# Wider row transfers, x by four tiles, own x from another queue, and bias additions on two engines, in a graph convolution on eight cores

### What is the reference?

```python
# x: (8192, 256) f32, adj: (8192, 8192) f32, W: (256, 256), b: (256,)
h = jnp.maximum(_layernorm(x, axis=-1), 0.0)
deg = adj.sum(axis=1)
dis = (deg + 1e-08) ** (-0.5)
a_norm = dis[:, None] * adj * dis[None, :]
out = x + (a_norm @ h) @ W.T + b
```

### What does the change do?

Row transfers are a whole tile (4 MB) for tiles 0 to 8, half a tile for tiles 9 to 23, a third for 24 to 42, and half again from 43; the last tile ends in five small transfers instead of a third cut in three. The row area becomes one run of 8208 numbers per partition that is divided three ways; early transfers also use chunk slots that no chunk holds yet (20 to 35 until tile 9, 32 to 35 until tile 24), and the two late extra slots become four chunk slots wide. x of the other tiles comes by four tiles into two slots, instead of by two into four. Own x of the last two quarters is issued from ScalarE's queue, later than before. VectorE adds the bias for two of the four quarters. The sum over a tile's partial sums reads only as many columns as there are.

```diff
-THIRDS = (2736, 2736, 2720)
-END_WIDTHS = (512, 512, 336)
-PIECE = THIRDS[0] // 2
-ROW_SLOTS = 6
+ROW_FLOATS = 8208
+AT_FLOATS = 1024
+THIRDS, HALF_ROWS = (2736, 2736, 2720), (4096, 4096)
+ROW_THIRDS = ((0, 2736), (2736, 2736), (5472, 2736))
+ROW_HALVES = ((0, 4096), (4096, 4096))
+WHOLE_UNTIL, EARLY_UNTIL, LATE_WIDE_FROM = 9, 24, 43
+EARLY_AT = {("early", 0, 0): range(32, 36), ("early", 1, 0): range(20, 28), ("early", 2, 0): range(28, 36)}
+EARLY_WHOLES = (("early", 1, 0), ("early", 2, 0))
+WIDE = 4
+END_WIDTHS = (512, 512, 512, 352, 160)
 for _n in range(OTHERS):
-    _widths = [_w // 2 for _w in THIRDS for _ in range(2)]
+    _spans = (N,) if _n < WHOLE_UNTIL else THIRDS if EARLY_UNTIL <= _n < LATE_WIDE_FROM else HALF_ROWS
+    _widths = [_w // 2 for _w in _spans for _ in range(2)]
     if _n == OTHERS - 1:
-        _widths[4:] = [_w for _w in END_WIDTHS for _ in range(2)]
+        _widths[2:] = [_w for _w in END_WIDTHS for _ in range(2)]
...
+ROW_SLOT = (ring(0, WHOLE_UNTIL, [(MIDDLE, 0, N), *EARLY_WHOLES])
+            + ring(WHOLE_UNTIL, EARLY_UNTIL, [(MIDDLE, *half) for half in ROW_HALVES] + [(EARLY, 0, 0)])
+            + ring(EARLY_UNTIL, LATE_WIDE_FROM, [(MIDDLE, *third) for third in ROW_THIRDS]))
+ROW_SLOT += ring(LATE_WIDE_FROM, OTHERS - 1, [(WIDE_ROWS, i, 0) for i in range(WIDE_SLOTS)] + [(MIDDLE, *half) for half in ROW_HALVES])
...
-GROUP = 2
+GROUP = 4
-GROUP_SLOTS = 4
+GROUP_SLOTS = 2
-FIRST_STATS = (-1, 0.35, 0.7, 1.05)
-FIRST_NORMS = (-0.9, 0.68, 1.02, 1.4)
+FIRST_STATS = (-1, 0.35)
+FIRST_NORMS = (-0.9, 0.68)
...
-OWN_X_AHEAD = (4, 4, 2.5, 2.5)
+OWN_X_AHEAD = (4, 4, 1.6, 1.6)
+OWN_X_FROM_ACT = 2
...
-    + [(OWN_X_STEP[b], 3, "own_x", b) for b in range(QUARTERS)]
+    + [(OWN_X_STEP[b], 3, "own_x", b) for b in range(OWN_X_FROM_ACT)]
...
+    + [(OWN_X_STEP[b], 4, "own_x", b) for b in range(OWN_X_FROM_ACT, QUARTERS)]
...
-    + [(ADD_STEP[i], 5, "bias", a) for i, a in enumerate(FINAL_QUARTERS)])
+    + [(ADD_STEP[i], 5, "bias", a) for i, a in enumerate(FINAL_QUARTERS) if i % 2 == 0])
...
-        row_sb = sb("row_sb", [T, ROW_SLOTS, PIECE])
+        row_sb = sb("row_sb", [T, ROW_FLOATS])
...
+            def load_own_x(b):
+                own = slice(b % 2 * QUARTER_TILES, (b % 2 + 1) * QUARTER_TILES)
+                before = range((b - 2) * QUARTER_TILES, (b - 1) * QUARTER_TILES)
+                act.wait_ge(products_done, max(LAST_OF_TILE["own", m] for m in before) + 1)
+                act.dma_start(hd_own[:, own, :], x_own[b]).then_inc(own_x_loaded[b], 16)
...
             dve.wait_ge(dis_own_ready, len(PARTS))
+            for a in FINAL_QUARTERS[1::2]:
+                dve.wait_ge(b_loaded, 16)
+                dve.wait_ge(x_back_loaded[a], 16)
+                nc.vector.tensor_tensor(x_back[a], x_back[a], b_spread, ALU.add).then_inc(xb_dve_ready, 1)
             for i, a in enumerate(FINAL_QUARTERS):
-                dve.wait_ge(xb_ready, i + 1)
+                if i % 2 == 0:
+                    dve.wait_ge(xb_ready, i // 2 + 1)
+                else:
+                    dve.wait_ge(xb_dve_ready, i // 2 + 1)
```

More of the change, by code:

```diff
@@ L31 @@
 OWN_PAIRS = OWN_TILES // 2
-THIRDS = (2736, 2736, 2720)
-THIRD_FIRST = (0, 2736, 5472)
-END_WIDTHS = (512, 512, 336)
-PIECE = THIRDS[0] // 2
-ROW_SLOTS = 6
+ROW_FLOATS = 8208
[6 more added lines that the diff above has]
+EARLY_WHOLES = (("early", 1, 0), ("early", 2, 0))
+WIDE_SLOTS = 2
+WIDE = 4
+END_WIDTHS = (512, 512, 512, 352, 160)
 LOADS, LOADS_OF, LOAD_STEP = [], [], []
@@ L56, with ring, shares_floats @@
 END_FROM = len(LOADS) - 2 * len(END_WIDTHS)
[L59 to L71, removed]
+ROWS_AT = [T * (N * LOADS[2 * p][0] + LOADS[2 * p][1]) for p in range(len(LOADS) // 2)]
+def ring(first_tile, before_tile, slots):
+    return [slots[i % len(slots)] for i in range((min(LOADS_OF[before_tile][0], END_FROM) - LOADS_OF[first_tile][0]) // 2)]
+EARLY, MIDDLE, WIDE_ROWS = "early", "row", "wide"
+ROW_SLOT = (ring(0, WHOLE_UNTIL, [(MIDDLE, 0, N), *EARLY_WHOLES])
+            + ring(WHOLE_UNTIL, EARLY_UNTIL, [(MIDDLE, *half) for half in ROW_HALVES] + [(EARLY, 0, 0)])
+            + ring(EARLY_UNTIL, LATE_WIDE_FROM, [(MIDDLE, *third) for third in ROW_THIRDS]))
+ROW_SLOT += ring(LATE_WIDE_FROM, OTHERS - 1, [(WIDE_ROWS, i, 0) for i in range(WIDE_SLOTS)] + [(MIDDLE, *half) for half in ROW_HALVES])
+ROW_SLOT += [(WIDE_ROWS, 0, 0), (WIDE_ROWS, 1, 0), (MIDDLE, 0, 4096), (MIDDLE, 4096, 4096)][len(ROW_SLOT[LOADS_OF[LATE_WIDE_FROM][0] // 2:]) % 4:][:1]
+ROW_SLOTS = sorted(set(ROW_SLOT))
+def shares_floats(a, b):
+    if a[0] != b[0]:
+        return False
+    if a[0] == MIDDLE:
+        return a[1] < b[1] + b[2] and b[1] < a[1] + a[2]
+    return a == b or a[0] == EARLY and not set(EARLY_AT[a]).isdisjoint(EARLY_AT[b])
+ROW_BEFORE = [max((b for b in range(p) if shares_floats(ROW_SLOT[b], ROW_SLOT[p])), default=None) for p in range(END_FROM // 2)]
+ROW_USE = [sum(ROW_SLOT[b] == ROW_SLOT[p] for b in range(p + 1)) for p in range(END_FROM // 2)]
+assert len(ROW_SLOT) == END_FROM // 2
 SUM_SLOTS = 4
-MOST_SUMS = len(LOADS_OF[-1])
+MOST_SUMS = max(len(loads) for loads in LOADS_OF)
 SUMS_BEGIN = {LOADS_OF[n][e]: n - SUM_SLOTS + 1 for n in range(SUM_SLOTS, OTHERS) for e in range(2)}
@@ L211, in in_slots @@
     for i, _ in enumerate(last):
+        banned = {s for rows, slots in EARLY_AT.items() for s in slots if i < len(CHUNKS) and CHUNKS[i][0] < (
+            EARLY_UNTIL if rows == (EARLY, 0, 0) else WHOLE_UNTIL) + 0.5}
         if i == len(CHUNKS):
             for _ in range(WIDE_SLOTS):
-                first = min(range(AT_SLOTS - 2), key=lambda s: max(last[held[b]] for b in range(s, s + 3)))
-                wide.append([(s, None, held[s]) for s in range(first, first + 3)])
-                held.update({s: len(last) - 1 for s in range(first, first + 3)})
+                first = min(range(AT_SLOTS - WIDE + 1), key=lambda s: max(last[held[b]] for b in range(s, s + WIDE)))
+                wide.append([(s, None, held[s]) for s in range(first, first + WIDE)])
+                held.update({s: len(last) - 1 for s in range(first, first + WIDE)})
         if i in JOINED:
@@ L219, in in_slots @@
         elif i + 1 in JOINED:
-            take(min(range(AT_SLOTS - 1), key=lambda s: (max(free_at(s), free_at(s + 1)), s % 2)), i)
+            take(min((s for s in range(AT_SLOTS - 1) if not {s, s + 1} & banned),
+                     key=lambda s: (max(free_at(s), free_at(s + 1)), s % 2)), i)
         elif SUM_SLOT not in held and i >= first_in_sum_slot and last[i] < NEVER:
@@ L223, in in_slots @@
         else:
-            take(min((s for s in range(AT_SLOTS + 1) if s < AT_SLOTS or (s in held and last[i] < NEVER)), key=free_at), i)
+            take(min((s for s in range(AT_SLOTS + 1) if s not in banned and (s < AT_SLOTS or (s in held and last[i] < NEVER))),
+                     key=free_at), i)
     return out, wide
@@ L244 @@
 X_STEP = [X_TILES[i][0] - X_AHEAD for i in range(GROUPS)]
-FIRST_STATS = (-1, 0.35, 0.7, 1.05)
-FIRST_NORMS = (-0.9, 0.68, 1.02, 1.4)
+FIRST_STATS = (-1, 0.35)
+FIRST_NORMS = (-0.9, 0.68)
 STATS_STEP = [FIRST_STATS[i] if i < GROUP_SLOTS else X_TILES[i][0] - X_AHEAD + 1.0 for i in range(GROUPS)]
-NORM_STEP = [FIRST_NORMS[i] + 0.01 * j if i < GROUP_SLOTS else X_TILES[i][0] - X_AHEAD + 1.7 + 0.2 * j
+NORM_STEP = [FIRST_NORMS[i] + 0.01 * j + (0.3 * j if i else 0) if i < GROUP_SLOTS else X_TILES[i][0] - X_AHEAD + 1.7 + 0.4 * j
              for n in range(OTHERS) for i in range(GROUPS) for j in range(GROUP) if X_TILES[i][j] == n]
-OWN_X_AHEAD = (4, 4, 2.5, 2.5)
+OWN_X_AHEAD = (4, 4, 1.6, 1.6)
+OWN_X_FROM_ACT = 2
 OWN_X_STEP = [PART_ENDS[part_of(b * QUARTER_TILES)] - OWN_X_AHEAD[b] for b in range(QUARTERS)]
-OWN_STATS_STEP = [step + 1.0 for step in OWN_X_STEP]
-OWN_NORM_STEP = [OWN_X_STEP[m // QUARTER_TILES] + 1.5 + 0.1 * (m % QUARTER_TILES) for m in range(OWN_TILES)]
+OWN_STATS_STEP = [step + (1.0 if b < OWN_X_FROM_ACT else 0.75) for b, step in enumerate(OWN_X_STEP)]
+OWN_NORM_STEP = [OWN_STATS_STEP[m // QUARTER_TILES] + 0.5 + 0.1 * (m % QUARTER_TILES) for m in range(OWN_TILES)]
 EVICT_STEP = [44.5 + 0.1 * i for i in range(QUARTERS)]
@@ L296, in build_program @@
     nc = bass.Bass("TRN2", target_bir_lowering=False)
-    rows = nc.dram_tensor("rows", [OTHERS, len(THIRDS), T, 2 * PIECE], F32, kind="ExternalInput").ap()
+    rows = nc.dram_tensor("rows", [OTHERS * T * N], F32, kind="ExternalInput").ap()
     turned = nc.dram_tensor("turned", [len(CHUNKS), T, 2 * BANK], F32, kind="ExternalInput").ap()
@@ L338, in build_program @@
         b_sb = xs[:, (GROUPS - GROUP_SLOTS) % GROUP_SLOTS, 0, :]
+        b_spread = b_sb.rearrange("p (m f) -> p m f", m=1).to_broadcast([T, QUARTER_TILES, FD])
         def slot(at_slot):
@@ L360, in build_program @@
                for h in range(HALVES)]
-        row_loaded = [sem(f"row_loaded{s}") for s in range(ROW_SLOTS // 2 + WIDE_SLOTS)]
+        row_loaded = {s: sem(f"row_loaded_{s[0]}{s[1]}_{s[2]}") for s in ROW_SLOTS}
```

(52 more changed lines are left out.)

### What does the profiler show before the change?

How to read it: one execution, slowest core, us unless ns; L and a number is a source line. 1 busy time by engine, 2 the same in 40 slices (tenths; PEclk the granted TensorE clock), 3 DMA queues, 4 the chain that set the end, 5 groups by cost and what they waited for, 6 DMA issues and landing times.

```text
span 688.0 us, 6376 instructions; the slowest of 8 cores (666.4 to 688.0 us)
## 1 busy us (share of the span) xinstructions
PE 514.5 (75%) x1272; PEld 257.8 (37%) x1272; DVE 342.8 (50%) x488; ACT 242.0 (35%) x370; POOL 392.3 (57%) x385
## 2 busy tenths in 40 slices
PE   0567657654525597967767685799789999999997
PEld 0323213222212233422222232344335546566886
DVE  3745545432543364454444644655446554654655
ACT  2434334222212243333232323441233333444551
POOL 2643633778999955456665676628888574100005
PEclk9888898887866699988977898999989999999999
DMA  8999999999999999999999999999999999999996
GB/s 323 412 398 425 426 423 424 422 422 418 421 420 417 425 411 423 426 421 418 424 425 420 422 414 411 401 403 423 420 418 425 417 417 385 383 423 422 423 417 234
DMA packets 41222, 282.09 MB, mean 410 GB/s; under 512 B 4576, under 2 KB 4704, under 8 KB 18912
## 3 DMA queue, kind: packets, MB, share of 16 engines
q1 hardware_dynamic: 37584, 275.14, 96.4%
q10 hardware_dynamic: 3600, 6.56, 2.5%
HBM read 279.58 MB, written 2.10 MB: 409 GB/s over the span
## 4 chain that ended last, share of the span: by engine, by line
DMA 65%; PE 15%; DVE 8%; POOL 7%; issue 3%; ACT 1%; POOLq 1%; SPq 1%; ACTq 0%; DVEq 0%
DMA row_sb<-rows 49%; PE acc L538 15%; DVE sums L676 7%; DMA at<-rows 6%; POOL at_sum L795 6%; DMA at<-turned 5%; DMA at<-x_own 3%; DMA xs<-x_others 1%; POOLq L851 0%; ACT row_sb L608 0%; POOL at L801 0%; DVE xs L701 0%; POOL dis_own L822 0%; ACT hd_own L638 0%; ACTq L456 0%
## 5 line engine op out<-in xcount | busy, mean ns | idle before, releaser
L538 PE MATMUL acc<-at,xs 128*128 128x512 f32 (+1 forms) x752 | 358.0, 636 | 151.5 <-ACT xs L614 151.4
L795 POOL TENSOR_TENSOR at_sum<-at_sum,at 128x512 f32<-128x512 f32 (+1 forms) x282 | 324.9, 1152 | 141.0 <-DMA at<-turned 109.8
L676 DVE TENSOR_REDUCE sums<-row_sb 128x1 f32<-128x1368 f32 (+1 forms) x135 | 212.5, 1574 | 280.3 <-DMA row_sb<-rows 279.9
L538 PEld LDWEIGHTS acc<-at,xs 128*128 128x128 f32 x752 | 158.5, 215 | 346.6 <-issue 343.9
L608 ACT ACTIVATE row_sb<-row_sb 128x1368 f32<-128x1368 f32 (+1 forms) x135 | 180.7, 1338 | 284.4 <-DMA row_sb<-rows 284.0
L538 PE MATMUL acc<-at,hd_own 128*128 128x512 f32 (+1 forms) x280 | 106.3, 531 | 0.4 <-ACT hd_own L638 0.4
L805 POOL TENSOR_TENSOR dis<-dis,mhalf 128x1 f32<-128x1 f32 x48 | 26.4, 550 | 105.6 <-DVE dis L681 105.6
L538 PEld LDWEIGHTS acc<-at,hd_own 128*128 128x128 f32 x280 | 53.1, 190 | 52.4 <-issue 50.5
L614 ACT ACTIVATE xs<-xs,dis 128x256 f32<-128x256 f32 x44 | 22.3, 508 | 108.6 <-POOL dis L805 108.6
L701 DVE TENSOR_SCALAR xs<-xs,mv,rstd 128x256 f32<-128x256 f32 x48 | 33.0, 695 | 2.2 <-POOL rstd L811 2.1
L811 POOL TENSOR_TENSOR rstd<-vare,mhalf 128x2 f32<-128x2 f32 x24 | 17.0, 707 | 23.0 <-DVE vare L696 23.0
(11 more groups left out here) (42 smaller groups left out, 127.7 us busy)
## 6 DMA issues: line engine op xcount, KB each, us to landing
row_sb<-rows SPq DMA_DIRECT2D x90, 1368.0 KB, 11.8
row_sb<-rows SPq DMA_DIRECT2D x45, 1360.0 KB, 12.7
at<-turned SPq DMA_DIRECT2D x64, 512.0 KB, 14.3
at<-turned SPq DMA_DIRECT2D x31, 1024.0 KB, 12.8
at<-rows SPq DMA_DIRECT2D x6, 1368.0 KB, 14.7
xs<-x_others ACTq DMA_DIRECT2D x24, 256.0 KB, 8.0
at<-rows SPq DMA_DIRECT2D x2, 1360.0 KB, 14.7
hd_own<-x_own SPq DMA_DIRECT2D x4, 512.0 KB, 12.6
```

The costliest lines, as they stand in the source:

```text
L538: last = pe.matmul(acc[h][a][:, at_column:at_column + T * CHUNKS[c][5]], scaled[:, h * T:(h + 1) * T], chunk_tile(c, j), start=(k == FIRST ...
L676: nc.vector.tensor_reduce(row_sum(q), row_piece(q), AX_X, ALU.add).then_inc(dve_summed, 1)
L795: nc.gpsimd.tensor_tensor(columns, columns, chunk_tile(c, j), ALU.add).then_inc(chunk_added, 1)
```

### What were the times without the change?

| what | value |
|---|---|
| time, median of three runs | 689.82 us |
| time of the profiled execution | 689.44 us |
| its span, slowest core | 688.0 us |
| spans of the working cores | 686.4 to 688.0 us |
| busy: TensorE, VectorE, ScalarE, GpSimd | 75%, 50%, 35%, 57% |
| DMA queues q1 and q10, share of 16 engines | 96.4% and 2.5% |
| read and written | 279.58 MB and 2.10 MB, 409 GB/s over the span |
| mean granted TensorE clock on the slowest core | 0.890 |
| SyncE waits for row slots, on ScalarE's sums and on VectorE's | 440.8 + 16.3 us and 23.7 us |
| SyncE waits for chunk slots, on TensorE | 36.4 us |
| SyncE waits ahead of an own x load, on TensorE | 6.2 us, once |
| last load (own x, for the final addition) lands at | 677.6 us |

### Did it help?

The kernel needs nearly the same time, 0.27% less.

The changed kernel takes 688.11 us (median of 19 runs, 686.86 to 689.67) against 689.82 us (median of 19, 688.76 to 692.32); the ratio is 0.9973, 95% interval 0.9966 to 0.9980. That is 1.7 us faster, where 4.8 us were forecast. The profiled execution has a span of 686.9 us on its slowest core (core 3).

What follows compares the result with a forecast made beforehand. It took loads to bound the kernel up to about 510 us and TensorE after. Packets 3, deeper slots at the start 1.3 and own x 0.5 us off 689.8 gave 685.0 us, range 680.5 to 689.3.

Steps and rivals of the forecast that it cites:

- Loads set the pace up to about 510 us, TensorE after it: Whole kernel: row and chunk loads limit until about 510 us, then TensorE to 683.9 us; sooner loads after 510 matter little.
- Fewer packets are worth 3 to 4 us: Row and x loads: about 7,200 fewer packets at 6 to 10 ns each, about 3 us of it before tile 36.
- Deeper slots at the start win back 1 to 1.5 us of the first three slices' deficit: Start of the loads: deeper slots recover 1 to 1.5 us lost in the first three slices.
- Own x off the loads' queue is worth 0.5 us near 430 us: Loads' queue near 430 us: removing a 6.2 us wait there gains about 0.5 us of the dip.
- Later sums of wide pieces cost nothing where thirds remain: Row sums: wide pieces take 2.3 us instead of 1.6, at no cost where thirds remain.
- Halving GpSimd's bias additions gains at most 0.5 us and VectorE gives about that back, the sum being nil: Tail: halving GpSimd's additions removes at most 0.5 us; VectorE, adding before its 6.8 us of closing work, returns about that.
- The rival named for the other side: ScalarE's queue: four-tile x slots free later and block it, delaying row sums and slots; about 692 us, chance of slower 0.10.

### Why the prediction missed: the loads gained nearly what it said, VectorE's additions gave a third back

The main cause of the small outcome: the degrees, and so the row loads and sums, came 4.1 us sooner at tiles 24 to 37 (mean of the four working cores), TensorE turned that into an end 2.9 us sooner, and the end of the kernel is set no more by TensorE but by VectorE, whose two new bias additions run just ahead of the closing work (the 16 operations that scale the result and add x plus bias). With the additions alone moved back to GpSimd the kernel took 686.73 us (0.9957) instead of 688.11 (0.9973). The split alone, in the kernel before, made it slower (691.29 us against 690.17, ratio 1.0018, interval 1.0008 to 1.0027).

The forecast was 4.8 us and 1.7 came, 3.1 short. With the additions alone moved back the time falls by 1.4 us, with the last rows loaded and summed in thirds besides by another 0.8, which the times alone do not resolve, and 0.9 us of the forecast is left that no run recovers.

**"Loads set the pace up to about 510 us, TensorE after it": held.** TensorE's last long wait ended 4.5 us sooner near 500 us (496.7 against 501.2, mean of four cores). What the prediction did not foresee is that TensorE would wait for a sum again near 630 us once the change was in (see the wide pieces below).

**"Fewer packets are worth 3 to 4 us": held as far as it was tested, and it was the main source of the gain.** Row transfers fell from 146 to 110 (about 105 were named) and packets from 41,222 to 34,307 (6,900 fewer, where 7,200 were named). With each transfer of tiles 0 to 23 cut into pieces again, and slots, waits and sums left wide, the packets were 41,220, the lead of the degrees at tiles 24 to 37 (how much sooner they come than in the kernel before) fell from 4.1 to 0.4 us, and the kernel took 691.81 us. The packets' own durations in the profile tell why: mean 418.4 ns for 10,944 B in the kernel before, 616.7 for 16,384 B and 1228.2 for 32,768 B in the one after, that is 26.2, 26.6 and 26.7 B/ns; and 86.6 ns for 2,048 B against 162.0 for 4,096 B, where two of the first take 173.2. The Trainium skill, page "DMA: Bandwidth & Descriptors", section "Rules for kernel authors", asks for at least 1 MiB in one DMA. Here more than that still paid: pieces of 1.4 MB in tiles 0 to 8 and 1.05 MB in tiles 9 to 23 cost 3.7 us against 4.2 and 2.1 MB. No run took back the wider x transfers by themselves.

**"Deeper slots at the start win back 1 to 1.5 us of the first three slices' deficit": they did, but less of it lasted.** With the early transfers in pieces and the deep slots kept, 19.89 MB had landed by 51.6 us against 19.16 in the kernel before (mean of four cores); 0.73 MB at 422 GB/s are 1.7 us. At 400 us 0.18 MB were left of it, 0.4 us, and the lead of the degrees at tiles 24 to 37 was 0.4 us too; the changed kernel was 1.60 MB ahead there, 3.8 us. Some of that loss can be packets: by then that kernel has moved some 720 more than the kernel before (2,160 more for rows, 1,440 fewer for x). The 3.7 us over the 6,912 packets that the pieces add, times 16 engines, are 8.6 ns for each, and by that price 720 packets are 0.4 us. So an estimate of what depth leaves at tiles 24 to 37 is 0.8 us, and of what the packets give there 3.3; the two add up to 4.1 by the way they are worked out, and no run took back the depth alone.

**"Own x off the loads' queue is worth 0.5 us near 430 us": no sign of it.** The slices there moved 406 and 385 GB/s after, 411, 401 and 403 before; between 380 and 470 us the loads waited 31.0 us for TensorE's chunk slots, 6.6 ahead of own x and 35.6 for row slots before, and 30.8, none and 41.3 after (means of four cores). The wait ahead of own x came back as a wait for row slots. No run tested this part by itself.

**"Later sums of wide pieces cost nothing where thirds remain": true as worded, but they do not remain at the end.** From tile 43 pieces are 2048 wide again: VectorE's sum takes 2.29 us instead of 1.58. The lead fell from 3.0 us at tile 42 to 1.8 at 43, and TensorE, which had not stopped there before, waited 0.3 to 2.9 us near 630 us. Core 3 of the changed kernel, the sum and the matmuls that wait for it:

```profile
629.24 2.29 DVE L712 TENSOR_REDUCE sums<-at 128x1 f32<-128x2048 f32 x1 [2.66 <-DMA at<-rows]
...
633.28 1.10 PE L566 MATMUL acc<-at,xs 128*128 128x512 f32 x2 [2.88 <-ACT xs L642]
```

With the late part in thirds again the wait was 0.4 us in the mean instead of 1.2, and TensorE ended 0.5 us sooner; the time was the same (688.22 us), as VectorE still held the end. Another part of the lead, from 4.2 us at tile 37 to 3.0 at tile 42, went before any late half was summed. In this stretch only rows are loaded, into three slots that come free with their sums, and the wider slots open one tile later than before. The row loads of core 5 that ran at this pace, before (first fence) and after (second), by the timeline of SyncE's issues:

```profile
568.29 35.07 SPq L481 DMA_DIRECT2D row_sb<-rows  x10
```

```profile
563.67 45.27 SPq L513 DMA_DIRECT2D row_sb<-rows  x13
```

From the first issue to the last that is 3.9 us for each third before and 3.7 after, where 1,368 KB at 424 GB/s take 3.3. In the two kernels with thirds to the end and the wider slots from tile 42 the lead at tile 42 was 3.1 and 3.5 us, so this explains a part at most; the rest stays open.

**"Halving GpSimd's bias additions gains at most 0.5 us and VectorE gives about that back, the sum being nil": this is the step that failed.** The prediction counted the split of the additions as neutral. It costs 1.4 us: VectorE's closing work lagged TensorE's end by 1.1 us before, by 2.7 after, and by 1.2 with the additions moved back. Two things were missed. The first is position: the additions stand ahead of all 16 closing operations, although the first of these needs only the first quarter, and the last x to be added lands late: at 674.68 us on core 3, and VectorE's second addition began at 674.77. No run placed the additions between the closing operations, so the share of the position in the 1.4 us stays open. The second is their duration, for which the prediction had no row and named none: beside GpSimd's own additions they took 2.34 and 3.13 us, and each ended 1.08 us after an addition of GpSimd. An estimate from these rows: had the second taken 1.08 us from 674.77, the closing work could have begun at 675.85 instead of 677.82, near the 675.72 at which it began on the same core with the additions moved back. So most of the delay would be the time that VectorE waited for GpSimd's operation.

**The rival named for the other side, ScalarE blocked on x slots of four tiles: did not come.** The degrees of all tiles from 8 to 47 came sooner than before; only among tiles 0 to 6, the first of them loaded in one piece of 4 MB, some came later.

With both parts undone, the additions and the late halves, the kernel took 685.91 us (0.9947): 3.9 us less than before, so the loads' lead of 4.1 us then reaches the end nearly whole. The prediction's terms for the loads added up to 4.8 us and were thus near to what they gave; what it missed is that VectorE's additions take back 1.4 us, and the late wide pieces 0.5 to 0.9 us of TensorE's lead.

### What carries over to other kernels?

When two engines end close together, an addition moved from one to the other is free only if the receiving engine has nothing behind it that ends the kernel. Here leaving the additions where they were was better by 1.4 us; placing them behind the closing operations that don't need them was not tried. A lead won early in a load-bound stretch has to be followed through every later limit: here 4.1 us at the degrees were 2.9 at TensorE and 1.3 at the last operation. Wide transfers pay while the loads are the limit, and narrow ones where an engine waits for the sum of the last piece (here that shortened TensorE's wait from 1.2 to 0.4 us, and no time by itself).

### What did the runs show of the hardware?

Two-input additions on VectorE and GpSimd took turns. On core 3 of the changed kernel GpSimd's first addition (128x1024) ran from 671.17 to 673.53 us; VectorE's, begun at 672.26, ended at 674.61. GpSimd's second began at 673.55 and ended at 676.82; VectorE's second, begun at 674.77, ended at 677.90. VectorE's ended 1.08 us after GpSimd's each time, on all four cores within 0.02 us, as if it had worked only from there; and GpSimd's second took 3.27 us, where with all four on GpSimd each took 2.35 to 2.38. The Trainium skill, page "SBUF — State Buffer", section "SBUF: two separate sides", calls the port pair that these two engines share an exclusive lock that is held for the whole instruction, by a VectorE operation with two inputs in SBUF too when GpSimd's reads SBUF. The trace agrees, with the 1.08 us and the 3.27 us above.

Packets still gained from size well above 10 KB: 10,944 B took 418 ns in the kernel before and 424 in the changed one (26.2 and 25.8 B/ns), 32,768 B took 1,228 ns (26.7 B/ns), 2 to 3% more. Longer packets in tiles 0 to 23 alone were worth 3.7 us of 688.
